# A panel step in a new order, with other fillers

## What was changed

`FILL_T` and `FILL_END` get other widths, less ahead of the sums and more behind them in the first phases. With two or more live tiles VectorE now takes the ratio first, then the sign and the panel's products, then the norm, and issues the reciprocals, `v_low` and `x_low` behind the second column of QX; alpha is read from the bank that the panel's row is picked into, and the matmul that fetched it separately is gone. With one live tile ScalarE forms `v_col` and `x_low`, VectorE takes the reciprocals before QX, and TensorE does the panel's pairs ahead of the matrix product.

```diff
-        FILL_T = ((512, 512), (512, 512), (512, 512), (512, 256))
-        FILL_END = ((512,), (512,), (256,), (256,))
+        FILL_T = ((), (), (384,), (512,))
+        FILL_END = ((512, 384), (512, 384), (512,), (320,))
...
-        rowsum = slot(4, P)
+        rowsum, nudge = (slot(4, 2 * P)[:, P * k:P * (k + 1)] for k in range(2))
+        FIRST = (T - ROWS + 1) * P - 1
...
-                    if k and not by_rows(ph):
-                        e.wait_ge(h_t, turned(n))
-                    else:
-                        e.wait_ge(h_q, n)
+                    e.wait_ge(h_q, n)
...
                 e.tensor_copy(cT[:, j:n], RC)
+                if not by_rows(ph):
+                    e.wait_ge(h_qs, 2 * n - FIRST - 1)
                 e.tensor_scalar(PW[:, h, 0, 1 + k], v_col[:, h], RC, None, ALU.mult).then_inc(h_v, 1)
...
                 e.activation(ROOT, aa, ACT.Sqrt, bias=tiny[:, :]).then_inc(h_root, 1)
+                if not by_rows(ph):
+                    if n > FIRST + 1:
+                        e.wait_ge(h_v, j)
+                    e.wait_ge(h_nb, n)
+                    e.activation(v_col[:, ph:T], eye[:, ph:T, n], ACT.Identity, scale=nEp[:, n:n + 1],
+                                 bias=PW[:, ph, 0, 0:1]).then_inc(h_qs, 1)
+                    e.wait_ge(h_qx, 2 * n - FIRST)
+                    e.activation(x_low[:, ph:T], QX[:, par, ph:T, 0], ACT.Identity, scale=RM,
+                                 bias=nudge[:, n + 1 - ph * P:n + 2 - ph * P]).then_inc(h_qs, 1)
...
                     e.wait_ge(h_sq, n)
-                    e.matmul(early[:, 0:1], ones[:, :], AC, start=True, stop=True)
-                    e.matmul(early[:, 1:2], eye[:, ph, n:n + 1].to_broadcast([P, P]), PW[:, ph, 0, 0:1], start=True,
-                             stop=True).then_inc(h_dot, 1)
+                    e.matmul(early[:, 0:1], ones[:, :], AC, start=True, stop=True).then_inc(h_dot, 1)
                     if k:
                         e.wait_ge(h_w, j)
                         e.wait_ge(h_v, j)
...
                     for t in live:
                         mm = e.matmul(pick[:, 0:2], a_of(t), PW[:, t, :, 0], start=(t == ph), stop=(t == T - 1))
                     mm.then_inc(h_al, 1)
+                    if k:
+                        e.wait_ge(h_w, j)
+                        e.wait_ge(h_v, j)
+                        for t in live:
+                            e.matmul(pairs[:, 0, :, 0:1 + k], a_of(t), PW[:, t, :, 0:1 + k], start=(t == ph), stop=(t == T - 1))
+                        e.matmul(pairs[:, 1, :, 0:1 + k], eye[:, ph, n:n + 1].to_broadcast([P, P]), PW[:, ph, :, 0:1 + k],
+                                 start=True, stop=True).then_inc(h_t, 1)
                     if new:
                         e.wait_ge(h_X, updates(blk))
                     for mt in live:
...
                             mm = e.matmul(cols[:, 2 * mt:2 * mt + 2], X[:, kt, mt * P:(mt + 1) * P], PW[:, kt, :, 0],
                                           start=(kt == ph), stop=(kt == T - 1))
                     mm.then_inc(h_q, 1)
-                    if k:
-                        e.wait_ge(h_w, j)
-                        e.wait_ge(h_v, j)
-                        for t in live:
-                            e.matmul(pairs[:, 0, :, 0:1 + k], a_of(t), PW[:, t, :, 0:1 + k], start=(t == ph), stop=(t == T - 1))
-                        e.matmul(pairs[:, 1, :, 0:1 + k], eye[:, ph, n:n + 1].to_broadcast([P, P]), PW[:, ph, :, 0:1 + k],
-                                 start=True, stop=True).then_inc(h_t, 1)
                 keep_warm(e, FILL_T[ph])
 
                 e.wait_ge(h_p, n)
+                if not by_rows(ph):
+                    e.wait_ge(h_qs, 2 * n - FIRST - 1)
                 for t in live:
                     mm = e.matmul(dots[:, 0:2], v_col[:, t:t + 1].to_broadcast([P, P]), QX[:, par, t, 0:2],
                                   start=(t == ph), stop=(t == T - 1))
...
         def house_vector(e):
 
             e.memset(tiny[:, :], 1e-30)
+            e.tensor_scalar(nudge, ident[:, :], -NUDGE, None, ALU.mult)
             e.memset(rows[:, 0:P], 0.0).then_inc(s_X0, 1)
             e.tensor_tensor(x_low[:, :], X[:, :, 0], below[:, :, 0], ALU.mult).then_inc(s_X0, 1)
             e.wait_ge(s_X0, 9)
...
                     e.scalar_tensor_tensor(out=v_low[:, h], in0=PW[:, h, 0, 0], scalar=1.0, in1=PW[:, h, 0, 0], op0=ALU.mult,
                                            op1=ALU.mult, accum_out=AC).then_inc(h_sq, 1)
 
-            def root(e, n, ph, NB):
-
-                aa, alpha = (early[:, 0:1], early[:, 1:2]) if by_rows(ph) else (pick[:, 0:1], pick[:, 1:2])
-                if by_rows(ph):
-                    e.wait_ge(h_root, n)
-                else:
-                    e.wait_ge(h_al, n)
+            def sign(e, n, alpha):
+                e.wait_ge(h_al, n)
                 e.tensor_scalar(SGN, alpha, 0.0, -0.5, ALU.is_lt, ALU.add).then_inc(h_sgn, 1)
-                e.reciprocal(RA, aa).then_inc(h_sgn, 1)
+
+            def excess(e, n, aa):
+                e.reciprocal(RA, aa).then_inc(h_off, 1)
                 e.wait_ge(h_root, n)
+                e.wait_ge(h_off, 2 * n - 1)
+                e.tensor_scalar(OFF, ROOT, ROOT, RA, ALU.mult, ALU.mult).then_inc(h_off, 1)
+
+            def norm(e, n, NB):
                 e.wait_ge(h_sgn, 2 * n - 1)
-                e.tensor_tensor(HALF, ROOT, SGN, ALU.mult)
+                e.tensor_tensor(HALF, ROOT, SGN, ALU.mult).then_inc(h_sgn, 1)
+                e.wait_ge(h_off, 2 * n)
                 e.wait_ge(h_sgn, 2 * n)
-                e.tensor_scalar(OFF, ROOT, ROOT, RA, ALU.mult, ALU.mult).then_inc(h_off, 1)
-                e.wait_ge(h_off, n)
                 e.scalar_tensor_tensor(out=NB, in0=OFF, scalar=3.0, in1=HALF, op0=ALU.subtract, op1=ALU.mult).then_inc(h_nb, 1)
-                return alpha
 
             def reflector(e, n, h, NB):
-                if by_rows(n // P) and n > 1:
-                    e.wait_ge(h_v, n - 1)
                 e.wait_ge(h_nb, n)
                 e.scalar_tensor_tensor(out=v_col[:, h], in0=eye[:, h, n], scalar=NB, in1=PW[:, h, 0, 0], op0=ALU.mult, op1=ALU.add)
 
             def scales(e, n, alpha, NB):
+                e.wait_ge(h_nb, n)
                 e.tensor_scalar(NG[:, 1, n:n + 1], alpha, NB, NB, ALU.add, ALU.mult).then_inc(h_den, 1)
 
             def lows(e, n, h):
+                e.wait_ge(h_am, n)
+                e.wait_ge(h_rec, n)
+                e.tensor_scalar(v_low[:, h], a_low[:, h], RN, RC, ALU.mult, ALU.mult).then_inc(h_low, 1)
+
+            def inverses(e, n):
                 e.wait_ge(h_den, n)
                 e.reciprocal(RR, NG[:, :, n]).then_inc(h_rec, 1)
-                e.wait_ge(h_am, n)
-                e.wait_ge(h_rec, n)
-                e.tensor_scalar(v_low[:, h], a_low[:, h], RN, RC, ALU.mult, ALU.mult)
 
             lengths(e, 1)
             for j, n, ph, k, par, last, blk in steps():
...
                 live = T - ph
                 take = prod[:, 0:4 * live * k].rearrange("p (x t m) -> p x t m", x=2, t=live) if k else None
                 both = take.rearrange("p x t (c k) -> p x t c k", c=2) if k else None
-
-                alpha = root(e, n, ph, NB)
+                now = cols[:, 2 * ph:2 * T].rearrange("p (t x) -> p t x", x=2)
+                alpha = pick[:, 0:1] if by_rows(ph) else pick[:, 1:2]
+
                 if by_rows(ph):
-                    reflector(e, n, h, NB)
-                    scales(e, n, alpha, NB)
-                    lows(e, n, h)
+                    e.wait_ge(h_root, n)
+                    excess(e, n, early[:, 0:1])
+                    sign(e, n, alpha)
                     if k:
-                        e.wait_ge(h_al, n)
                         for x in range(2):
                             mm = e.tensor_tensor(both[:, x].rearrange("p t c k -> p c t k"),
                                                  (pairs[:, 0], apart)[x][:, :, 1:1 + k].unsqueeze(2).to_broadcast([P, 2, live, k]),
                                                  PW[:, h, ::-1, 1:1 + k].rearrange("p t c k -> p c t k"), ALU.mult)
                         mm.then_inc(h_prod, 1)
+                    norm(e, n, NB)
                 else:
+                    sign(e, n, alpha)
+                    excess(e, n, pick[:, 0:1])
+                    norm(e, n, NB)
                     if k:
                         e.wait_ge(h_t, turned(n))
-                        if live == 1:
-                            mm = e.tensor_tensor(both[:, :, 0], pairs[:, :, :, 1:1 + k],
-                                                 PW[:, ph, ::-1, 1:1 + k].unsqueeze(1).to_broadcast([P, 2, 2, k]), ALU.mult)
-                        else:
-                            for x in range(2):
-                                mm = e.tensor_tensor(both[:, x].rearrange("p t c k -> p c t k"),
-                                                     pairs[:, x, :, 1:1 + k].unsqueeze(2).to_broadcast([P, 2, live, k]),
```

(49 more changed lines are left out.)

## The computation

```python
L_norm = d_inv_sqrt[:, None] * L * d_inv_sqrt[None, :]
_, U = jnp.linalg.eigh(L_norm)
agg = jnp.einsum('mn,bnd->bmd', U.T, features)
...
return jnp.einsum('nm,bmd->bnd', U, out)
...
x = _layernorm(x + _L0_gnn_ref(x, adj, ...), axis=-1)
x = _layernorm(x + _L1_gnn_ref(x, adj, ...), axis=-1)
x = _layernorm(x + _L2_gnn_ref(x, adj, ...), axis=-1)
x = _layernorm(x + _L3_gnn_ref(x, L3_gnn_W, adj), axis=-1)
```

## Baseline

| | |
|---|---|
| time, median of 3 | 6324.21 us (6321.54 to 6332.79) |
| profiled execution, its time and span | 6307.57 us, 6305.9 us |
| PE busy, DVE busy, ACT busy, POOL busy | 4643.2, 4095.2, 864.8, 687.0 us |
| stretch 322 to 1280 us (four tiles): PE busy, DVE busy, granted clock | 909.01, 485.02 us, 0.98 |
| stretch 1280 to 2120 us (mostly three tiles): the same | 785.46, 447.50 us, 0.99 |
| stretch 2850 to 3447 us (mostly one tile): the same | 562.77, 439.82 us, 0.96 |
| a step near 1904 us (three tiles) | products start at 1904.27, the next at 1911.22 |
| a step near 2501 us (two tiles) | sums start at 2500.11, the next at 2505.86 |
| a step near 3200 us (one tile) | L436 starts at 3200.58, the next at 3204.19 |
| fillers of one step near 1904 us | two of 512 columns ahead of the sums 1.96 us, one of 512 behind them 1.10 us |
| filler behind the sums near 2501 us | one of 256 columns, 0.68 us |

### One profiled run, no edit

The page is one execution under the profiler, slowest core; times in us unless marked ns, Lnnn a source line. Parts: engine busy times, 40 slices in busy tenths (PEclk is TensorE's granted clock), DMA queues, the critical chain, the costliest instruction groups (busy, mean ns, idle before and its releaser), DMA issues. The chain is left out here.

```text
span 6305.9 us, 93584 instructions
## 1 busy us (share of the span) xinstructions
PE 4643.2 (74%) x28558; PEld 2856.8 (45%) x28558; DVE 4095.2 (65%) x22275; ACT 864.8 (14%) x2171; POOL 687.0 (11%) x3141
## 2 busy tenths in 40 slices
PE   6399999999999999999998989990000000678888
PEld 2166666665565566666666444440000000454444
DVE  3644544555555555555777999999999888234555
ACT  1100000000000000000000212220000000015555
POOL 0011111111111111112333000000000000000000
PEclk9699999999999988888999999995555555898887
DMA  1000000000000000000000000000000000000000
GB/s 38 26 1 1 1 1 1 2 1 1 1 1 1 1 1 1 1 1 1 1 1 1 1 0 1 1 1 0 1 1 0 1 1 6 3 0 6 9 7 9
DMA packets 30024, 21.18 MB, mean 3 GB/s; under 512 B 2672, under 2 KB 28784, under 8 KB 29552
## 3 DMA queue, kind: packets, MB, share of 16 engines
q1 hardware_dynamic: 29552, 15.80, 0.8%
HBM read 11.61 MB, written 4.19 MB: 3 GB/s over the span
## 5 line engine op out<-in xcount | busy, mean ns | idle before, releaser
L237 PE MATMUL bank<-below,ones 128*128 128x512 f32 x3060 | 1508.4, 605 | 0.0
L1777 PE MATMUL bank<-stats,ones 128*128 128x1 f32 x2 | 0.6, 346 | 1052.4 <-DVE stats L1105 1052.4
L237 PEld LDWEIGHTS bank<-below,ones 128*128 128x128 f32 x3060 | 535.2, 202 | 275.5 <-issue 275.5
L295 PEld LDWEIGHTS bank<-QX,v_col 128*128 128x128 f32 x2550 | 350.1, 198 | 481.3 <-DVE QX L424 434.2
L350 DVE TENSOR_SCALAR sc<-bank 128x1 f32<-128x1 f32 x510 | 80.5, 158 | 735.6 <-ACT sc L225 695.7
L1777 PEld LDWEIGHTS bank<-stats,ones 128*128 128x128 f32 x2 | 0.5, 309 | 1052.6 <-issue 1052.6
L295 PE MATMUL bank<-QX,v_col 128*128 128x2 f32 x2550 | 362.7, 254 | 136.9 <-DVE QX L424 133.8
L807 PE MATMUL bank<-junk,fm 128*128 128x512 f32 x1024 | 460.3, 592 | 0.0
L222 ACT ACTIVATE arena<-bank 128x128 f32<-128x128 f32 x383 | 106.3, 278 | 2291.1 <-PE bank L251 2291.1
L1048 DVE SCALAR_TENSOR_TENSOR arena<-arena,w1raw 128x4 f32<-128x4 f32 x2048 | 358.6, 217 | 0.6
L251 PE MATMUL bank<-X,PW 128*32 128x128 f32 x7392 | 337.4, 282 | 13.2 <-DVE X L450 8.0
(11 more groups left out here) (440 smaller groups left out, 8764.2 us busy)
## 6 DMA issues: line engine op xcount, KB each, us to landing
xs<-in_x SPq DMA_DIRECT2D x32, 256.0 KB, 3.1
out_dram<-arena SPq DMA_DIRECT2D x16, 256.0 KB, 2.3
adj<-in_adj SPq DMA_DIRECT2D x1, 1024.0 KB, 5.7
junk<-in_level_masks SPq DMA_DIRECT2D x1, 896.0 KB, 4.8
arena<-in_L_gnn_alpha_train SPq DMA_DIRECT2D x1, 256.0 KB, 2.8
arena<-in_L_gnn_b SPq DMA_DIRECT2D x4, 64.0 KB, 5.4
arena<-in_L_gnn_W SPq DMA_DIRECT2D x1, 192.0 KB, 2.2
w1raw<-in_L_gnn_W SPq DMA_DIRECT2D x1, 128.0 KB, 5.2
```

The costliest lines, as they stand in the source:

```text
L237: e.matmul(bank[7][:, 0:width], ones[:, :], below[:, 0, 0:width], start=True, stop=True)
L295: mm = e.matmul(dots[:, 0:2], v_col[:, t:t + 1].to_broadcast([P, P]), QX[:, par, t, 0:2], start=(t == ph), stop=(t == T - 1))
```

## Timing with the edit

New time over old: 1.1156, so slower.

The changed kernel takes 7051.38 us (median of 4 runs, 7044.3 to 7073.45). The ratio to the kernel before is 1.1156, 95% interval 1.1127 to 1.1186: slower by 11.6%. The profiled span grew from 6305.9 to 7055.0 us, by 749.1 us, and 747.6 us of that lie in the 510 steps.

| live tiles | steps | before, us | after, us | difference | median step before, after | clock before, after |
|---|---|---|---|---|---|---|
| 4 | 127 | 965.8 | 1313.5 | +347.7 | 7.37, 10.30 | 0.98, 0.67 |
| 3 | 128 | 879.9 | 1205.8 | +325.9 | 6.73, 9.04 | 0.99, 0.62 |
| 2 | 128 | 822.8 | 893.9 | +71.1 | 5.89, 6.68 | 0.84, 0.64 |
| 1 | 127 | 454.2 | 457.1 | +2.9 | 3.53, 3.42 | 0.99, 0.93 |

The account below looks back on a forecast made before the run. It took each of the 510 reflector steps as a ring through VectorE and TensorE. Gains of about 25 us (four and three tiles), 38 (two) and 45 (one) made some 108 us less, 6216; it predicted 6210 us, range 6100 to 6340.

Parts of the forecast that it names:

- the clock as an afterthought: Two-tile stretch at granted clock 0.85: wider late fillers may lift it or lost early ones lower it; leaned to a gain.
- The rival: Four- and three-tile steps: without early fillers TensorE idles nearly 2 us, clock drops; a fifth pay, 184 us; slower 0.25.
- The late filler on the path: Behind the sums, before the next products: wider filler adds about 0.65 us with four and three tiles, 0.42 with two.
- The order: Two to four tiles, VectorE's root-to-sums stretch: reciprocals, v_low and one TensorE pass pair leave the path, 0.7 us a step.
- One tile: Behind the sums, VectorE's late pieces last 0.44 us longer; ScalarE and earlier reciprocals save about 0.35 us, 45 us in 128 steps.

## Afterwards

### Why the prediction was wrong

The prediction was 6210 us, range 6100 to 6340, faster with a chance of 0.68; the kernel takes 7051.38 us. **The main cause is TensorE's clock.** The change took away the fillers ahead of the sums in the phases of four and three tiles and most of them with two, and the granted clock in these phases went from 0.98, 0.99 and 0.84 to 0.67, 0.62 and 0.64. With only the early fillers put back into the changed kernel, the clock is 0.98 or more there again and the time 6103.64 us, 947.7 us less.

- *The step that failed: the clock as an afterthought.* The prediction saw that the fillers' place could move the clock, wrote that wider late fillers "may lift that or the lost early ones lower it", leaned to a gain, and put the clock at nothing in its sum. No row supported that lean. The row at hand spoke against it: with two tiles the kernel before ran at 0.85 although TensorE was busy 689.16 of 730.00 us there, so even with its fillers a busy TensorE did not always have the full clock. The prediction priced the fillers as a cost on the path alone; the helper that issues them is called `keep_warm`, and in these runs the clock is what they buy.
- *The rival was right in kind and too small.* It said that without early fillers TensorE idles nearly 2 us a step and the clock drops, and let a fifth of 255 steps pay, 184 us in all. TensorE did idle (1.23 us in a three-tile step, 1.68 in a four-tile step), and every step paid: all 127 four-tile steps took over 9 us, the median 10.30, where with the early fillers back 122 took under 8, the median 7.14, a difference of 3.16 us. Its parts are read off the timelines: sums 1.87 instead of 1.05, two fillers 3.33 instead of 1.75, products 1.73 instead of 1.08, together 3.05 us. So the fraction was the term that was mis-sized, a fifth where all paid. The runs give no rule for that fraction: with the same 896 columns all ahead of the sums, 36 of the 127 four-tile steps took under 8 us and the rest did not. Of the 947.7 us, the four- and three-tile phases hold 361 (1313.5 - 952.3) and 349 (1205.8 - 856.9).
- *The late filler on the path: right.* The prediction priced the wider late fillers at 0.65 us in 255 steps and 0.42 us in 128, 220 us. With the early fillers there in both, the wide late fillers make the difference between 5883.36 and 6103.64 us: 220.3 us.
- *The order: right, and somewhat under-sized.* Taking the reciprocals and the low column out of VectorE's stretch and one pair of passes out of TensorE's was put at 0.7 us a step. With the old fillers the new order takes 5883.36 us, 440 us less than before, and the mean step fell by 0.77 and 0.82 us with four and three tiles. The traces show it where it was expected: from ScalarE's root to VectorE's sum over the panel (L412, now L419) the median went from 2.68 to 1.99 us with four tiles and from 2.62 to 1.68 with three, and from TensorE's sum for the norm (L255, now L264) to the root from 0.64 to 0.42 with both. With three tiles 0.25 us of this is lost again: the early fillers end after VectorE is ready, and the sums start 0.53 us behind the start of QX's second column, against 0.28 before. With two tiles the mean step fell by 1.61 us, because the clock rose there too, from 0.84 to 0.99, with the same fillers in a shorter step.
- *One tile: over-sized.* 0.35 us a step was expected, and the median step fell by 0.11 us (3.53 to 3.42). The wait for VectorE behind the sums did shrink, but it was 0.36 us in the median before, not the 0.44 of the step that was read, and is 0.10 now. And part came back ahead of them: from the sign (L350, now L355) to the norm (L358, now L368) VectorE took 3205.76 - 3205.11 = 0.65 us before and 3865.37 - 3864.58 = 0.79 us after, since the ratio now waits for its reciprocal ahead of the norm's half. Step by step against the same step before, the medians are 0.26 us less behind the sums, 0.15 more up to the norm, 0.06 more from there to QX's second column, where the reciprocals now stand, and 0.08 less from there to the sums. The phase as a whole grew by 2.9 us all the same, since 16 of its 126 steps had time at the lower clock; with the early fillers back it took 436.0 us at a clock of 1.00.

So the terms for the order and for the late filler stood, and the term that was left out was larger than both: the early fillers' going cost 947.7 us, most of it by the clock. With the 220.3 us of the late ones the new fillers cost 1168 us against the old ones in the new order (7051.38 - 5883.36), and 1043 us in the old order, while the order itself gains 440 us.

Not settled: how few early columns would do. 1024 ahead with 512 or 896 behind hold the clock at 0.98 to 0.99 in the new order with four and three tiles; 896 ahead and none behind, or 1536 behind and none ahead, do not (0.61 and 0.78 with four tiles). Whether the columns ahead or all of them decide was not told apart: 896 ahead with some behind was not run.

### What to carry to other kernels

A filler has two prices, its time where it stands on the path and the clock if it goes, and the two are best tested apart: here the order and the fillers changed together, and a gain of 440 us was buried under a loss of 1168 us. Put fillers into the stretch in which the tensor engine would otherwise wait, as long as they end before the awaited data comes. Behind the last result before a dependency the 384 added columns were paid in full, 0.64 to 0.67 us a step, and where the clock had fallen the two late fillers took 3.33 us in place of 1.75. When a change removes fillers from a loop, run that alone first, read the granted clock in half-microsecond stretches through one step, and count the steps that pay: here it was all of them in one kernel and some of them in another.

### What the runs showed of the hardware

The clock took only two levels: the half-microsecond stretches show 0.50 (1.2 GHz) and 1.00 (2.4 GHz), and other values only in stretches in which it changes. The Trainium skill, page "TensorE: Matmul & The Clock Gate", section "Part 1: The HAM clock gate", says the same (K, the granted part of the clock pulses, is one of two values; a third that it names is for three or more busy cores of a die), and the traces of this one core agree.

A busy TensorE is not enough to keep the upper level. With 896 filler columns all ahead of the sums, TensorE was busy through every half microsecond from 1706.00 on, and the clock still fell at about 1708.3, early in the fillers, behind 1.6 us of narrow matmuls (1 to 56 columns); the last idle time before, 0.38 us, ended at 1705.67. That the narrow matmuls are the reason is not shown. With two tiles the kernel before was busy 95% of its time (779.40 of 824.00 us) at a clock of 0.84. The same page says in that section that the gate follows how busy the engine has recently been. Here the profile's busy time did not by itself tell which level was granted; the clock's own column did.

The clock's turns and the loop's can fall into step. In the changed kernel's four-tile phase the clock falls once a step: 109 of the 121 distances from one fall to the next are 10.24 us, and the median step is 10.30 us. The same length comes back with other work in the step: the median four-tile step is 10.30 us in the old order with the new fillers and 10.28 us with 1536 columns all behind the sums, with 127 falls in 127 steps in both. So in such a phase 640 more filler columns on the path did not show in the time. Which of the two sets the pace, the clock or the loop, no run shows.
